# Small attention products in three runs a group, x turned by DMA, LayerNorm of the next group in the slots

## The chip, the core and the metric

One core of a Trainium2 chip runs the whole program. Its engines are TensorE (PE, matrix products into PSUM; its weight loads are shown as PEld), VectorE (DVE), ScalarE (ACT), GpSimd (POOL) and SyncE (SP, which here only issues DMAs). The metric is the device time of one execution in microseconds. Each engine has its own instruction stream; semaphores order them.

## The reference

The input x has 8 x 1024 tokens of 512 numbers. What is computed, cut to what matters:

```python
xn = _layernorm(x)
qkv = xn @ W_qkv + b_qkv            # 16 heads of 32
q, k, v = qkv[:, :, 0] * SCALE, softmax(qkv[:, :, 1], axis=-1), qkv[:, :, 2]
attn = einsum('bnhd,bngd->bnhg', q, k)      # heads against heads, within one token
out = einsum('bnhg,bngd->bnhd', attn, v)
h = gelu(_ternary_linear(xn, w_up))         # 512 -> 2048, input divided by its rms
return x + out + _ternary_linear(h, w_down) # 2048 -> 512, h divided by its rms
```

So attention mixes the 16 heads of each token and no tokens with each other: for each token two products of 16 x 16 by 32. `_ternary_linear` uses weights of -1, 0 and 1 from a threshold over the whole matrix.

## The kernel before, in words

The tokens are worked through in 16 groups of 512, each of four tiles of 128 tokens (`GROUPS`, `TILES`). Group 0 is written out, groups 1 to 14 are a hardware loop (`Fori`), group 15 is written out. In front of them stands a part that is run once: weights are loaded, scaled and turned.

x is kept as a high and a low float16 part (`xs`: two slots, each with both parts), which stand turned, with the channels on the partitions, in `xT` (one buffer for a group). The QKV weights are split the same way, so one projection of one tile (`project`) is 12 products of 128x128 by 128x512 (three of the four combinations of parts, four channel chunks). An up product (`up`) is 8 such products for all 512 tokens of the group, a down product (`down`) 4 for each of eight steps g of each tile.

TensorE's order is written by hand in its `group`. The slots, n = 0 to 3, hold for tile n the projections to k, q and v with four up products between them. Behind the k projection of slot n stand the scores of tile n - 1 (`scores`), and ahead of its v projection the weighting of tile n - 1 (`weigh`). Each of these is a run of 128 products of 32x32 float32: tokens are taken in pairs on the four 32-partition quarters, and `mask` (VectorE) clears what belongs to the other token of a pair. Scores are written to the one PSUM bank `sc`, the output of attention to the one bank `ov`. The down stage follows: four tiles by eight steps, on the two banks `ud`, with `scores(3)`, the turn of the sums of squares (`turn_sums`) and `weigh(3)` in tile 0, and four turns of the next group's x (`turn_x`, eight TensorE transposes each, into the two banks `tp`) in tiles 1 to 3. ScalarE copies each turned tile to `xT` (`x_out`).

The other engines follow in written orders of their own. VectorE, slot by slot: evacuate and shape k, q and v (`k_first`, `k_sum`, `q_first`, `q_turn`, `k_turn`, `v_first`, `v_turn`), low parts and squares of h (`h_parts`, `h_squares`), mask, output turns (`out_turn`, two 32x32-block transposes) and the sum with the residual (`add_x`) of the tile before. In the down stage it does the next group's LayerNorm (`ln_stats`, `ln_var`, `ln_scale`, `normalise`), `sum_squares`, `h_gains` and the four `final`, which evacuate the down products. ScalarE does `k_exp`, `gelu`, `h_hi`, `square`, the copies of x for the residual (`residual`) and the high parts of the next x (`x_hi`). POOL does `k_norm`, the sums of squares (`h_add`), the square roots (`ln_pow`, `h_pow`) and the low parts of x (`x_lo`). SP loads x of the next group (`x_next`, 1 MB) once this group's x is no longer needed, and stores each finished tile.

Waits that matter: `down(s, 1, 0)` waits for `sum_squares`; `down(s, i, 0)` with i of 2 and 3 for `final(s, i - 2)`; `final(s, 0)` stands behind `h_gains`, which waits for `h_pow`; the first up products of a group wait for all four `final` of the one before, and the first projection for its turned tile.

## Time and profile before

| | us |
|---|---|
| median of 3 runs | 1650.67 (1649.95 to 1651.09) |
| the profiled execution, as timed | 1650.12 |
| its span in the trace | 1648.2 |
| one group, from its first projection to the next group's | 99.51 |

The profile has several views. The page gives busy time by engine and the chain that ended last, followed backwards from the last instruction. The table by stretch gives the busy time of each engine between two times. The timeline lists instructions in the order of time: start, duration, engine, line of the kernel, operation, output and input, count, and in brackets the idle time before it with what ended it. A matrix product's duration runs from its start to its end, and products overlap in the pipeline, so what a product costs the stream is read from start to start. Names of what a group reads and writes are those of the memory objects; "region" is the large buffer that most working tiles are cut from.

### The profile page before, as it was taken

Reading aid. Unit: us, or ns where it says so; the run is one execution under the profiler, and the core shown is the slowest. Engines: PE = TensorE matmul, PEld = TensorE weight load, DVE = VectorE, ACT = ScalarE, POOL = GpSimd, SP = SyncE. Lnnn points to the kernel's source line nnn. Section 1 sums busy time; section 2 is a strip of 40 time slices with the busy share of each in tenths; the row PEclk is TensorE's granted clock in tenths of the full one; section 3 lists DMA queues with packets and bytes.
Section 4 is the critical chain, followed back from the end, with each engine's and each line's share of the span. In section 5 each row is a group of like instructions: output and inputs, shape, how many; then the busy total and the mean of one; then the engine's idle time right before and its main releaser. Section 6 shows DMA issues by size and latency. Waiting matters only on the chain.

```text
span 1648.2 us, 54026 instructions
## 1 busy us (share of the span) xinstructions
PE 1605.8 (97%) x23616; PEld 817.6 (50%) x23616; DVE 1050.8 (64%) x1738; ACT 779.6 (47%) x944; POOL 346.0 (21%) x286
## 2 busy tenths in 40 slices
PE   0999999999999999999999999999999999999999
PEld 0655554545545455554545545455554554545454
DVE  6874765747567474774747667475774747657473
ACT  4853645536354452635536354452635536354451
POOL 2112130221312122121221312122121221312120
PEclk9999999999999999999999999999999999999999
DMA  8000000000010000000000010000000000010000
GB/s 324 2 28 27 28 15 21 22 27 28 21 34 2 27 28 27 27 15 15 28 27 28 21 34 2 27 28 28 27 9 21 27 27 28 15 40 2 27 3 27
DMA packets 21285, 49.31 MB, mean 30 GB/s; under 512 B 1488, under 2 KB 1488, under 8 KB 20560
## 3 DMA queue, kind: packets, MB, share of 16 engines
q1 hardware_dynamic: 21072, 45.88, 7.7%
q8 instruction: 205, 3.36, 0.8%
q14 instruction: 8, 0.07, 0.0%
HBM read 29.10 MB, written 16.78 MB: 28 GB/s over the span
## 4 chain that ended last, share of the span: by engine, by line
PE 97%; issue 1%; DVE 1%; ACT 0%; DMA 0%; POOL 0%; DVEq 0%
PE proj L278 30%; PE ud L295 27%; PE ud L334 27%; PE ov L318 5%; PE sc L307 5%; PE tp L265 2%; PE ud L344 0%; PE tp L252 0%; DMA x_next<-in_L_attn_x_dram 0%; ACT wdT L740 0%; DVE xf L514 0%; DVE parts L414 0%; PE sc L252 0%; PE ov L252 0%; DVE stats L472 0%
## 5 line engine op out<-in xcount | busy, mean ns | idle before, releaser
L278 PE MATMUL proj<-wq,xT 128*128 128x512 f16 x2304 | 530.8, 380 | 20.0 <-issue 19.8
L295 PE MATMUL ud<-xT,wuT 128*128 128x512 f16 x2048 | 473.9, 379 | 0.8 <-ACT region L766 0.8
L334 PE MATMUL ud<-wdT,region 128*128 128x512 f16 x2048 | 462.6, 379 | 0.0
L278 PEld LDWEIGHTS proj<-wq,xT 128*128 128x128 f16 x2304 | 221.1, 98 | 284.9 <-issue 26.2
L888 POOL TENSOR_TENSOR region<-region 128x512 f32<-128x512 f32 x112 | 160.3, 1431 | 811.9 <-DVE region L589 811.9
L766 ACT ACTIVATE region<-ud 128x512 f32<-128x512 f32 x256 | 152.7, 597 | 340.1 <-PE ud L295 339.4
L295 PEld LDWEIGHTS ud<-xT,wuT 128*128 128x128 f16 x2048 | 196.3, 98 | 232.9 <-ACT region L766 1.3
L334 PEld LDWEIGHTS ud<-wdT,region 128*128 128x128 f16 x2048 | 195.3, 98 | 217.6
L582 DVE SCALAR_TENSOR_TENSOR region<-region 128x1024 f16<-128x1024 f32 x128 | 156.9, 1226 | 188.4 <-ACT region L779 188.3
L624 DVE SCALAR_TENSOR_TENSOR region<-ud,hn,region 128x512 f32<-128x512 f32 x64 | 48.0, 750 | 247.2 <-PE ud L334 246.7
L520 DVE SCALAR_TENSOR_TENSOR region<-proj,ln,bias 128x512 f32<-128x512 f32 x192 | 141.7, 738 | 88.4 <-PE proj L278 88.3
L779 ACT ACTIVATE region<-region 128x1024 f16<-128x1024 f32 x128 | 135.3, 1057 | 5.0
L772 ACT ACTIVATE region<-region 128x1024 f32<-128x1024 f32 x128 | 133.3, 1041 | 0.0
L746 ACT CAST xs<-xf 128x512 f16<-128x512 f32 x64 | 38.0, 618 | 194.8 <-DVE xf L514 194.8
L878 POOL TENSOR_TENSOR region<-region,kinv 128x512 f32<-128x512 f32 x64 | 67.2, 1050 | 267.4 <-DVE kinv L539 267.4
L784 ACT ACTIVATE region<-region 128x512 f32<-128x512 f32 x64 | 40.4, 631 | 172.3 <-DVE region L531 172.3
L753 ACT COPY xT<-tp 128x1024 f16<-128x1024 f16 x64 | 64.7, 1011 | 111.5 <-PE tp L265 111.5
L873 POOL TENSOR_TENSOR xs<-xf,xs 128x512 f16<-128x512 f32 x64 | 73.4, 1157 | 118.6 <-ACT xs L746 118.6
L318 PEld LDWEIGHTS ov<-region 32*32 32x32 f32 x8192 | 75.3, 104 | 27.1 <-issue 27.1
L307 PEld LDWEIGHTS sc<-region 32*32 32x32 f32 x8192 | 75.2, 104 | 27.1 <-issue 27.1
L589 DVE TENSOR_TENSOR region<-region 128x512 f32<-128x512 f32 x128 | 85.2, 666 | 0.0
L766 ACT ACT_TABLE_LOAD x64 | 82.1, 1283 | 1.1
(101 smaller groups left out, 1200.7 us busy)
## 6 DMA issues: line engine op xcount, KB each, us to landing
x_next<-in_L_attn_x_dram SPq DMA_DIRECT2D x16, 1024.0 KB, 5.2
out_dram<-region SPq DMA_DIRECT2D x64, 256.0 KB, 2.0
region<-in_L_ffn_w_up_dram SPq DMA_DIRECT2D x4, 1024.0 KB, 17.5
region<-in_L_ffn_w_down_dram SPq DMA_DIRECT2D x4, 1024.0 KB, 14.8
region<-in_L_attn_W_qkv_dram SPq DMA_DIRECT2D x4, 768.0 KB, 8.9
bias<-in_L_attn_b_qkv_dram SPq DMA_DIRECT2D x1, 768.0 KB, 12.0
```

Source lines behind the costliest of these rows:

```text
L278: last = pe.matmul(proj[n % 2][:], xT[:, part, c, i * P:(i + 1) * P], wq16[:, wpart, c, col * C:(col + 1) * C], start=(k == 0), stop=(k == ...
L295: last = pe.matmul(ud[f % 2][:], wuT[:, c, f * P:(f + 1) * P], xT[:, part, c, :], start=(c == 0 and part == 0), stop=(c == CC - 1 and part ...
L307: last = pe.matmul(sc[own, n], KT[own, i % 2, n], QT[own, i % 2, n], start=True, stop=True)
L318: last = pe.matmul(ov[own, n], af[own, i % 2, n], VT[own, i % 2, n], start=True, stop=True)
L334: last = pe.matmul(ud[i % 2][:], hT[:, part, f, i * P:(i + 1) * P], wdT[:, f, :], start=(f == 0 and part == 0), stop=(f == FC - 1 and part ...
L520: dve.scalar_tensor_tensor(out=dst, in0=proj[n % 2][:], scalar=gain[:, i:i + 1], in1=bias[:, col], op0=ALU.mult, op1=ALU.add).then_inc(pro ...
L582: dve.scalar_tensor_tensor(out=dst[1], in0=hp, scalar=H_SCALE, in1=dst[0], op0=ALU.mult, op1=ALU.subtract).then_inc(hlo_ready, 1)
L589: dve.tensor_tensor(hpart[:, p % 2], hsq[:, 0], hsq[:, 1], ALU.add).then_inc(hpart_ready, 1)
L766: act.activation(hf[:, p % 2, (f % 2) * GT:(f % 2 + 1) * GT], ud[f % 2][:], ACT.Gelu, scale=1.0 / X_SCALE).then_inc(gelu_done, 1)
L772: act.activation(hsq.rearrange("p a b -> p (a b)"), hf[:, p % 2], ACT.Square).then_inc(hsq_ready, 1)
L779: act.activation(hT[:, 0, 2 * p:2 * p + 2].rearrange("p a b -> p (a b)"), hf[:, p % 2], ACT.Copy, scale=H_SCALE).then_inc(hhi_ready, 1)
L888: pool.tensor_tensor(hacc, hpart[:, 0] if p == 1 else hacc, hpart[:, p % 2], ALU.add).then_inc(hacc_ready, 1)
```

## The change

- Attention. `sc` and `ov` become two banks each, `VT` four tiles. `scores(0)` and `scores(1)` run together in slot 2; `weigh(0)`, `weigh(1)`, `scores(2)` and `scores(3)` run together behind the second step of down tile 0; `weigh(2)` and `weigh(3)` together behind its last step. VectorE's masks, output turns and additions move with them.
- x. The banks `tp` are gone. From group 1 on each tile of x is turned by a DMA transpose that SP issues from `xs` to `xT`, once the last up product and projection of the group have been done; the next two tiles use the same two slots of `xs`. The first group's tiles are turned by TensorE as before, in the banks of `sc`.
- LayerNorm of the next group is done in slots 1 to 3, with the first two normalisations; the other two stand in the down stage. x is loaded two groups ahead, in two halves.
- The residual is loaded from memory by a DMA into `xres` at the group's start; ScalarE's copies are gone.

The diff, cut to its core (the declarations and the first group's functions `x_first` and `x_out` are left out):

```diff
@@ sync @@
+            def turn_x(i):
+                sp.dma_start_transpose(xT[:, :, :, i * P:(i + 1) * P].rearrange("p a c t -> p (a c) t"),
+                                       xs[:, i % 2].rearrange("p a c -> p (a c)")).then_inc(xT_in[i], 16)
+
+            def load_x(g, n):
+                sp.dma_start(x_next[:, 2 * n:2 * n + 2], x_groups[g][:, 2 * n:2 * n + 2]).then_inc(x_loaded[n], 16)
+
-            def group(s, more):
-                if more:
-                    sp.wait_ge(res_ready, 4 * s + 4)
-                    sp.wait_ge(xf_ready, 4 * s + 4)
-                    sp.dma_start(x_next[:], x_groups[s + 1]).then_inc(x_loaded, 16)
+            def group(s, ahead):
...
+                    sp.wait_ge(stored, 64 * s)
+                sp.dma_start(xres[:], x_groups[s]).then_inc(res_in, 16)
+                if ahead >= 1:
+                    sp.wait_ge(proj_done, 12 * s + 12)
+                    sp.wait_ge(up_done, 16 * s + 16)
+                    for n in range(2):
+                        sp.wait_ge(xlo_ready, 2 * (2 * s + n + 3))
+                        if ahead >= 2:
+                            load_x(s + 2, n)
+                        turn_x(2 * n)
+                        turn_x(2 * n + 1)
                 for i in range(TILES):
                     sp.wait_ge(final_ready, 4 * s + i + 1)
                     sp.dma_start(out_tiles[s, i], xres[:, i]).then_inc(stored, 16)
@@ tensor @@
                 if m == 0:
-                    pe.wait_ge(xT_ready, 4 * s + i + 1)
+                    pe.wait_ge(xlo_ready, 4 * s + i + 1)
+                    wait_if_any(pe, xT_in[i], 16 * s)
...
                 if f == 0:
-                    pe.wait_ge(xT_ready, 4 * s + 4)
+                    for i in range(1, TILES):
+                        wait_if_any(pe, xT_in[i], 16 * s)
...
-                wait_if_any(pe, af_ready, 4 * s + i)
+                wait_if_any(pe, af_ready, 4 * s + max(i - 1, 0))
...
-                wait_if_any(pe, o1_ready, 4 * s + i)
+                wait_if_any(pe, o1_ready, 4 * s + max(i - 1, 0))
...
-                    if n >= 1:
-                        scores(s, n - 1)
+                    if n == 2:
+                        scores(s, 0)
+                        scores(s, 1)
...
-                    if n >= 1:
-                        weigh(s, n - 1)
...
                         if i == 0 and g == 1:
+                            weigh(s, 0)
+                            weigh(s, 1)
+                            scores(s, 2)
                             scores(s, 3)
                         if i == 0 and g == 5:
                             turn_sums(s)
                         if i == 0 and g == 7:
+                            weigh(s, 2)
                             weigh(s, 3)
-                        if more and (i, g) in turned:
-                            turn_x(s + 1, turned[i, g])
@@ vector, group @@
                     k_first(s, n)
+                    if n == 2:
+                        mask(s, 0)
                     if n >= 1:
-                        mask(s, n - 1)
                         h_squares(s, 2 * n - 1)
                     k_sum(s, n)
+                    if n == 2:
+                        mask(s, 1)
                     q_first(s, n)
                     q_turn(s, n)
                     k_turn(s, n)
+                    if more and n == 1:
+                        ln_stats(s + 1, 0)
+                        ln_stats(s + 1, 1)
+                    if more and n == 2:
+                        ln_var(s + 1)
                     h_parts(s, 2 * n)
-                    if n >= 1:
-                        out_turn(s, n - 1)
+                    if more and n == 3:
+                        ln_scale(s + 1)
+                        normalise(s + 1, 0)
+                        normalise(s + 1, 1)
                     v_first(s, n)
                     v_turn(s, n)
                     h_squares(s, 2 * n)
-                    if n >= 1:
-                        add_x(s, n - 1)
 
                 h_parts(s, 7)
                 h_squares(s, 7)
                 if more:
-                    ln_stats(s + 1, 0)
+                    normalise(s + 1, 2)
+                mask(s, 2)
                 mask(s, 3)
+                out_turn(s, 0)
                 if more:
-                    ln_stats(s + 1, 1)
-                    ln_var(s + 1)
+                    normalise(s + 1, 3)
+                add_x(s, 0)
+                out_turn(s, 1)
                 sum_squares(s)
                 if more:
-                    ln_scale(s + 1)
                     proj_gains(s + 1)
+                add_x(s, 1)
                 h_gains(s)
                 final(s, 0)
-                if more:
-                    normalise(s + 1, 0)
-                    normalise(s + 1, 1)
+                final(s, 1)
+                out_turn(s, 2)
+                add_x(s, 2)
                 out_turn(s, 3)
-                final(s, 1)
                 add_x(s, 3)
-                if more:
-                    normalise(s + 1, 2)
-                    normalise(s + 1, 3)
                 final(s, 2)
                 final(s, 3)
@@ scalar @@
             def x_hi(g, i):
                 act.wait_ge(xf_ready, 4 * g + i + 1)
-                wait_if_any(act, x_turned, 4 * g + max(i - 1, 0))
+                if i < 2:
+                    wait_if_any(act, xT_in[i + 2], 16 * (g - 1))
+                else:
+                    wait_if_any(act, xT_in[i - 2], 16 * g)
...
-                    if n < 2:
-                        residual(s, 2 * n)
-                        residual(s, 2 * n + 1)
                     gelu(s, 4 * n + 2)
+                    if more and n == 3:
+                        x_hi(s + 1, 0)
+                        x_hi(s + 1, 1)
                     gelu(s, 4 * n + 3)
@@ gpsimd, group @@
                     k_norm(s, n)
+                    if more and n == 2:
+                        ln_pow(s + 1)
                     if n:
                         h_add(s, 2 * n)
+                    if more and n == 3:
+                        x_lo(s + 1, 0)
+                        x_lo(s + 1, 1)
                 h_add(s, 7)
                 if more:
-                    ln_pow(s + 1)
+                    x_lo(s + 1, 2)
+                    x_lo(s + 1, 3)
                 h_pow(s)
-                if more:
-                    for i in range(TILES):
-                        x_lo(s + 1, i)
```

## Rows read from the trace of the kernel before

**Rows 1.** Page: busy time by engine; chain that ended last, by engine

```profile
PE 1605.8 (97%) x23616; PEld 817.6 (50%) x23616; DVE 1050.8 (64%) x1738; ACT 779.6 (47%) x944; POOL 346.0 (21%) x286
...
PE 97%; issue 1%; DVE 1%; ACT 0%; DMA 0%; POOL 0%; DVEq 0%
```

**Rows 2.** Table by stretch: a whole group, then its slots

```profile
core 0: us, PE busy (x) PEld busy (x) DVE busy (x) ACT busy (x) POOL busy (x), PEclk, DMA share, GB/s
753.76:853.27 99.51, 99.29 (x1461) 50.02 (x1460) 63.27 (x107) 46.66 (x56) 21.32 (x17) 1.00 0.07 23
...
753.76:820.39 66.63, 66.63 (x1041) 33.15 (x1040) 48.80 (x71) 36.55 (x44) 11.25 (x10) 1.00 0.06 22
```

**Rows 3.** Timeline of TensorE, part of a slot: start, us, line, count

```profile
785.75 2.75 PE L278 MATMUL proj<-wq,xT 128*128 128x512 f16 x12
788.44 1.29 PE L307 MATMUL sc<-region 32*32 32x32 f32 x128
789.65 1.90 PE L295 MATMUL ud<-xT,wuT 128*128 128x512 f16 x8
791.39 2.75 PE L278 MATMUL proj<-wq,xT 128*128 128x512 f16 x12
793.98 1.89 PE L295 MATMUL ud<-xT,wuT 128*128 128x512 f16 x8
```

**Rows 4.** Timeline of TensorE, down stage and next group's start

```profile
820.39 1.89 PE L334 MATMUL ud<-wdT,region 128*128 128x512 f16 x8
...
835.56 0.61 PE L265 MATMUL tp<-ident,xs 128*128 128x128 f16 x8
836.01 3.62 PE L334 MATMUL ud<-wdT,region 128*128 128x512 f16 x16
...
853.27 2.76 PE L278 MATMUL proj<-wq,xT 128*128 128x512 f16 x12 [0.22 <-issue]
```

**Rows 5.** Weight loads of the score products: all of them; one run

```profile
L307 PEld LDWEIGHTS sc<-region 32*32 32x32 f32 x8192 | 75.2, 104 | 27.1 <-issue 27.1
...
788.43 1.18 PEld L307 LDWEIGHTS sc<-region 32*32 32x32 f32 x128 [0.42 <-issue]
```

**Rows 6.** Page: a DMA queue; DMA issues with size and us to landing

```profile
q1 hardware_dynamic: 21072, 45.88, 7.7%
...
x_next<-in_L_attn_x_dram SPq DMA_DIRECT2D x16, 1024.0 KB, 5.2
out_dram<-region SPq DMA_DIRECT2D x64, 256.0 KB, 2.0
```

**Rows 7.** Timeline of POOL and VectorE, down stage

```profile
820.32 1.65 POOL L888 TENSOR_TENSOR region<-region 128x512 f32<-128x512 f32 x1 [8.43 <-DVE region L589]
...
829.89 1.01 POOL L869 TENSOR_TENSOR hn<-hn,half 128x4 f32<-128x4 f32 x1
...
831.74 0.75 DVE L624 SCALAR_TENSOR_TENSOR region<-ud,hn,region 128x512 f32<-128x512 f32 x1
```

**Rows 8.** Groups by line: lo part, hi part, second transpose of the output

```profile
L873 POOL TENSOR_TENSOR xs<-xf,xs 128x512 f16<-128x512 f32 x64 | 73.4, 1157 | 118.6 <-ACT xs L746 118.6
...
L598 DVE STREAM_TRANSPOSE region<-region 128x512 f32<-128x512 f32 x64 | 45.5, 711 | 2.2
...
L746 ACT CAST xs<-xf 128x512 f16<-128x512 f32 x64 | 38.0, 618 | 194.8 <-DVE xf L514 194.8
```

**Rows 9.** Single records of TensorE's sequencer: count, ns, first and last start

```profile
L302 PEldq EVENT_SEMAPHORE  x1: 51/51/51, 784.5 to 784.5; - x1
...
L201 PEldq EVENT_SEMAPHORE  x1: 51/51/51, 784.6 to 784.6; - x1
...
L292 PEldq ALU_OP  x1: 32/32/32, 789.5 to 789.5; - x1
...
L326 PEldq ALU_OP  x3: 32/32/32, 823.4 to 823.7; - x3
...
L342 PEldq FUSED_REGOPS  x1: 37/37/37, 823.9 to 823.9; - x1
```

More of the change, by code:

```diff
@@ L173, in layer_kernel @@
         wt_out = sem("wt_out")
-        x_loaded = sem("x_loaded")
+        x_loaded = [sem(f"x_loaded{n}") for n in range(2)]
         stored = sem("stored")
@@ L179, in layer_kernel @@
         xf_ready, xhi_ready, xlo_ready = sem("xf_ready"), sem("xhi_ready"), sem("xlo_ready")
-        x_turned, xT_ready, res_ready = sem("x_turned"), sem("xT_ready"), sem("res_ready")
+        x_turned, xT_ready, res_in = sem("x_turned"), sem("xT_ready"), sem("res_in")
+        xT_in = [sem(f"xT_in{i}") for i in range(TILES)]
         proj_done, proj_out = sem("proj_done"), sem("proj_out")
@@ L217, in _ @@
                 sp.dma_start(pre["wdn"][:, c], w_down[c * P:(c + 1) * P, :]).then_inc(wdn_in[c], 16)
[L219 to L223 removed]
+            def turn_x(i):
[4 more added lines that the diff above has]
+            def group(s, ahead):
+                if isinstance(s, int) and s == 0:
+                    sp.wait_ge(wt_out, 32)
+                else:
[4 more added lines that the diff above has]
+                    sp.wait_ge(up_done, 16 * s + 16)
+                    for n in range(2):
+                        sp.wait_ge(xlo_ready, 2 * (2 * s + n + 3))
[3 more added lines that the diff above has]
+                        turn_x(2 * n + 1)
                 for i in range(TILES):
@@ L226, in group @@
                     sp.dma_start(out_tiles[s, i], xres[:, i]).then_inc(stored, 16)
-            group(0, True)
-            with sp.Fori(1, GROUPS - 1) as s:
-                group(s, True)
-            group(GROUPS - 1, False)
+            for n in range(2):
+                sp.wait_ge(xlo_ready, 2 * n + 2)
+                load_x(1, n)
+            group(0, 2)
+            with sp.Fori(1, GROUPS - 2) as s:
+                group(s, 2)
+            group(GROUPS - 2, 1)
+            group(GROUPS - 1, 0)
             sp.wait_ge(stored, 64 * GROUPS)
@@ L264, in turn_x @@
                     for c in range(CC):
-                        last = pe.transpose(tp[i % 2][:, (part * CC + c) * P:(part * CC + c + 1) * P],
+                        last = pe.transpose(x_banks[i % 2][:, (part * CC + c) * P:(part * CC + c + 1) * P],
                                             xs[:, i % 2, part, c * P:(c + 1) * P], ident[:])
@@ L306, in scores @@
                         own = slice(D * q, D * (q + 1))
-                        last = pe.matmul(sc[own, n], KT[own, i % 2, n], QT[own, i % 2, n], start=True, stop=True)
+                        last = pe.matmul(sc[i % 2][own, n], KT[own, i % 2, n], QT[own, i % 2, n], start=True, stop=True)
                 last.then_inc(sc_done, 1)
@@ L317, in weigh @@
                         own = slice(D * q, D * (q + 1))
-                        last = pe.matmul(ov[own, n], af[own, i % 2, n], VT[own, i % 2, n], start=True, stop=True)
+                        last = pe.matmul(ov[i % 2][own, n], af[own, i % 2, n], VT[own, i, n], start=True, stop=True)
                 last.then_inc(av_done, 1)
@@ L468, in ln_stats @@
             def ln_stats(g, pair):
-                dve.wait_ge(x_loaded, 16 * g + 16)
+                dve.wait_ge(x_loaded[pair], 16 * g + 16)
                 for i in range(2 * pair, 2 * pair + 2):
@@ L744, in x_hi, with x_first, x_out @@
                 act.wait_ge(xf_ready, 4 * g + i + 1)
-                wait_if_any(act, x_turned, 4 * g + max(i - 1, 0))
+                if i < 2:
+                    wait_if_any(act, xT_in[i + 2], 16 * (g - 1))
+                else:
+                    wait_if_any(act, xT_in[i - 2], 16 * g)
                 act.copy(xs[:, i % 2, 0], xf[:, i % 2]).then_inc(xhi_ready, 1)
-            def x_out(g, i):
-                if i == 0:
-                    wait_if_any(act, proj_done, 12 * g)
-                    wait_if_any(act, up_done, 16 * g)
-                act.wait_ge(x_turned, 4 * g + i + 1)
-                act.copy(xT[:, :, :, i * P:(i + 1) * P],
-                         tp[i % 2][:].rearrange("p (a c t) -> p a c t", a=2, c=CC)).then_inc(xT_ready, 1)
-            def residual(s, i):
-                if i == 0:
-                    act.wait_ge(x_loaded, 16 * s + 16)
-                    wait_if_any(act, stored, 64 * s)
-                act.copy(xres[:, i], x_next[:, i]).then_inc(res_ready, 1)
+            def x_first(i):
+                act.wait_ge(xf_ready, i + 1)
+                if i >= 2:
+                    act.wait_ge(x_turned, i - 1)
+                act.copy(xs[:, i % 2, 0], xf[:, i % 2]).then_inc(xhi_ready, 1)
+            def x_out(i):
+                act.wait_ge(x_turned, i + 1)
+                act.copy(xT[:, :, :, i * P:(i + 1) * P],
+                         x_banks[i % 2].rearrange("p (a c t) -> p a c t", a=2, c=CC)).then_inc(xT_ready, 1)
             def gelu(s, f):
```

56 lines of the change are left out of this document (23 added, 33 removed).

## Prediction

> **What bounds the kernel now.** I read the chain of waits first: TensorE holds 97% of the span, and no other engine more than 1% [rows 1]. VectorE is busy 64% [rows 1], so work can be added to it as long as nothing waits for it. The table by stretch says the same of one group, the 16th part of the tokens: of 99.51 us TensorE is busy 99.29, 66.63 in the slots (projections and up products) and 32.9 in the down stage, at the full granted clock, 2.4 GHz [rows 2]. So the time is a sum over TensorE's instruction stream, and an edit is worth what it takes out of that stream or puts in as a gap. The timeline of TensorE prices the stream. Twelve 128x512 products take 2.59 us from start to start (791.39 to 793.98), 0.216 each; a group has 400, 86.3 us. The other 13.2 us are eight runs of small products, the turn of the sums, four turns of x, and a gap of 0.22 us at the loop's end [rows 3, 4].
>
> A turn of x costs 0.45 us (835.56 to 836.01) [rows 4]. A run of 128 small products costs 1.32 us: the twelve products before it take 2.69 in place of 2.59 (785.75 to 788.44), and the run itself 1.21 (788.44 to 789.65) [rows 3]. Its weight loads go out in 1.18 us, of which the last lasts 0.10, so 127 steps take 1.08 us, 8.5 ns each [rows 5]. So 1.10 us of a run is products and 0.22 us is going in and out, whatever its length.
>
> **The change part by part, 1: the turns of x.** 32 TensorE transposes leave each of 15 groups (the first group keeps its own): 15 x 4 x 0.45 = 27.0 us off the path. ScalarE also loses the four copies out of PSUM and the four residual copies of a group, POOL nothing.
>
> Four DMA transposes of 256 KB a group take their place. None is in the trace, so I bound one. From below: a store of the same 256 KB lands in 2.0 us [rows 6]. From above: 1024 pieces of 256 bytes, if each cost what a packet costs now. The queue's 21072 packets take 7.7% of 16 engines' span, 0.096 us each [rows 6], so 64 pieces an engine are 6.2 us. The present packets are mostly of 2 KB and more and so pay mainly for bytes, which puts a transpose near the lower end: I take 3 us.
>
> What hides them is the down stage. They may start only when the last up product has read xT (820.39, [rows 4]). SP also waits for the lo parts of tiles 0 and 1. Tile 1's comes at about 824.3: POOL works on the sums to 821.97 [rows 7] and then needs 2 x 1.16 [rows 8]. Behind that wait, in SP's queue, come a load of half of x_next (512 KB, half of 5.2 us [rows 6], so 2.6), transposes 0 and 1, a second wait, a load, transposes 2 and 3, and the stores of the output. With T for one transpose, 0 and 1 have landed at 824.3 + 2.6 + 2T. Tiles 2 and 3 share their slots: ScalarE's copy (0.62) and POOL's subtraction (1.16) [rows 8] follow, then load and two transposes, all landed at about 831.8 + 4T.
>
> Two things are due. (a) POOL now does the square root for the output scale behind the lo parts of tiles 2 and 3. Down tile 2 waits for final 0, which waits for that root. With 32 more products before it and the merged runs (below), down tile 2 starts at about 842.3. Back from there go final 0 (0.75), the root with the small steps behind it (829.89 to 831.74, 1.85), POOL's 1.16, the 0.62 of ScalarE [rows 7, 8] and, as an estimate, 0.2 for handing on: transposes 0 and 1 must have landed by 837.7, so T may be up to 5.4 us. (b) The first up product of the next group is due at about 859.1: T up to 6.8 us. At 3 us both hold, and the transposes cost nothing on the path. If they were exposed, each microsecond of T above 5.4 would cost 2 us a group.
>
> The Trainium skill, page "DMA: Bandwidth & Descriptors", section "Latency and other measured facts", gives transposing DMAs 261 GB/s; by that, as an estimate, 256 KB would move in 1.0 us and the sum would be the same. Its table for a later chip's fast path says of earlier ones that the queue pushes one command per transposed tile; no row here shows what that would cost.
>
> **2: eight runs become three.** The same 1024 small products, in runs of 256, 512 and 256. Five times in and out go: 5 x 0.22 = 1.10 us a group. But the waits between two sets now stand inside a run. A set has two wait instructions of TensorE's sequencer before it. Today these are worked off at 784.5 and 784.6, 3.8 us before the run starts at 788.43, behind queued 512-column products; they cost nothing [rows 9, 3]. Inside a run nothing is queued: the first instruction behind a run shows at 789.5, where the run's last product starts too, and small products need a pair of instructions each 8.5 ns [rows 9, 5]. Sequencer records that stand next to each other lie about 0.11 us apart (three from 823.4 to 823.7, the second one behind them at 823.9) [rows 9]. So a seam costs 0.22 us less the lead of some 0.06 that I estimate from 789.5 against 789.51: 0.16. Net: 5 x (0.22 - 0.16) = 0.3 us a group, 4.8 us in 16. The bounds are a seam that costs nothing (17.6 us gained) and one with a register computation more, 0.34 a seam (9.6 us lost). I take the middle value, since the two wait instructions are there and the lead is small.
>
> **3: waits at the head of a group.** TensorE's first projection waits for the arrival of a transpose and for the lo part, where it waited for one thing. Behind the loop's branch the queue is empty, as the 0.22 us of issue before 853.27 shows [rows 4], so one more costs 0.11 x 15 = 1.7 us; bounds 0 and 3.4. The three more at up 0 stand behind 12 products.
>
> **4: work that moves on VectorE, ScalarE, POOL.** LayerNorm's statistics, its small steps and two of its normalisations go into the slots; one mask, three output turns and three additions leave them. The slots hold 48.80 us of VectorE in 66.63 [rows 2] and lose about as much as they get: nothing. ScalarE does two casts of 0.62 [rows 8] ahead of gelu 15, whose product ends only at 820.39 [rows 4], so gelu 15 is hardly later: nothing. In the down stage VectorE has in one row squares, two normalisations, two masks, two output turns (two transposes each), an addition and the sum of squares, some twelve operations of about 0.7 to 0.8 us (a transpose is 0.71 [rows 8]) from about 822.4 on, so until about 832 or 833; down tile 1 needs the sum at about 835.3, after 32 products, the run of 512 and the run of 256. Slack some 2 us: nothing. The residual is loaded by DMA at the group's start and is used in the down stage, 66 us later: nothing. The two halves of the first load of x gain nothing, as the first projection waits for the scaled weights.
>
> **Sum.** 27.0 + 4.8 - 1.7 = 30.1 us. The profiled execution took 1650.12 us (span 1648.2 and 1.9 around it), so 1620.0 for it. The median of the runs is 0.55 higher: 1620.6.
>
> **Rivals.** A, the forecast: 1620.6, its own range 1612 to 1630.
>
> B, the seams are free. Then only the going in and out counts, 17.6 in place of 4.8: 1608. For it: the wait conditions have long been true. Against it: the sequencer's records behind a run [rows 9]. The Trainium skill's rule ("TensorEngine Tiling (Array Packing)", "Key Properties") is that changing the tiling mode drains TensorE; the trace agrees with 0.22 us a run, and by that rule alone B would be the result.
>
> C, the transposes are slow; it ends on the other side. The place is down tile 2, behind final 0, POOL's root, its lo part of tile 3 and the landing of transpose 1. Price: 15 x 2 x (T - 5.4). At 6.2, my upper bound, 24 us are lost and 1644 is left; from 6.4 on the whole 30 us are gone and it is slower; at T = 8 it is 1620.6 + 78 = 1699. For it: transposing splits rows into pieces far below today's packets, and no row prices that. Against it: the DMA engines' share is 0.06 in the slots [rows 2], so nothing else holds them up.
>
> D, the seams cost 0.34: 1620.6 + 14.4 = 1635. For it: sums for wait values are often computed by a register instruction. Against it: none is seen before today's small runs.
>
> **How the numbers follow.** A 0.56, B 0.09, D 0.09, C 0.26. In C 0.01 is still faster, 0.05 within 0.2% (T near 6.4) and 0.20 slower. So faster 0.75, same 0.05, slower 0.20; 0.2%, some 3 us, is about what a measurement of this kernel can tell from none. Range 1604 to 1665: it has A, B and D and C up to T = 6.9; some 0.19 is left out, nearly all above.
>
> **What would show it.** The tile of x transposes has no rows on TensorE after the first group; a group from first projection to first projection takes 97.5 us; the small runs are three a group, of 2.6, 5.1 and 2.6 us. The table of DMA issues gives T: up to 5.4 and A holds. If TensorE is idle before down tile 2, released by VectorE's final, C holds. If the run of 512 takes 4.6, B; 5.6, D. The forecast is wrong if a fifth wait shows that I gave no cost: the sum of squares, gelu 15, or the branch.

## The result, and the profile after

| | before | after |
|---|---|---|
| median, us | 1650.57 (1649.95 to 1651.09) | 1899.61 (1891.5 to 1904.32) |
| ratio of after to before, 95% | | 1.1504 [1.1464, 1.1544] |
| the profiled execution; its span | 1650.12; 1648.2 | 1898.54; 1896.8 |
| mean granted clock of TensorE | 1.00 | 0.931 |
| a group, mean of the 14 in the loop | 99.25 | 114.9 |

The forecast was 1620.6, faster; it came out 249 us slower than before and above the range. 14 groups cost 15.6 us more each (219), the part up to group 1 13.3 and the last group 16.5.

The page after: busy time by engine, the queue for instructions, the chain by engine, two groups of products, and a DMA issue.

```profile
PE 1665.8 (88%) x23136; PEld 841.6 (44%) x23136; DVE 1092.7 (58%) x1738; ACT 688.8 (36%) x820; POOL 353.2 (19%) x286
...
q8 instruction: 218, 3.57, 0.8%
...
PE 87%; issue 11%; DVE 1%; ACT 0%; DMA 0%; POOL 0%; SPq 0%
...
L329 PE MATMUL sc<-region 32*32 32x32 f32 x8192 | 110.7, 214 | 111.9 <-issue 110.7
...
L340 PE MATMUL ov<-region 32*32 32x32 f32 x8192 | 93.5, 196 | 77.3 <-issue 76.3
...
xT<-xs SPq DMA_TRANSPOSE x60, 5.0
```

Beside [rows 1]: TensorE's chain has lost 10 points to "issue", time in which it waited for nothing that the profile shows. The idle time stands in front of the small products: 110.7 us before the scores, 76.3 before the weighting. The turns of x are gone from TensorE, and no wait of TensorE for a transpose stands in the waits, only ScalarE's, which costs nothing:

```profile
ACT xs L778 <- DMA xT<-xs: 152.0, 15, 11.0
```

TensorE's timeline of one group after; the rows left out are the slots, which run as in [rows 3], and the turn of the sums with 8 down products (940.09 to 942.34).

```profile
855.21 2.75 PE L299 MATMUL proj<-wq,xT 128*128 128x512 f16 x12
...
887.25 2.63 PE L329 MATMUL sc<-region 32*32 32x32 f32 x253
891.45 0.25 PE L329 MATMUL sc<-region 32*32 32x32 f32 x3 [1.57 <-issue]
891.63 1.90 PE L317 MATMUL ud<-xT,wuT 128*128 128x512 f16 x8
...
920.22 2.42 PE L340 MATMUL ov<-region 32*32 32x32 f32 x238
925.17 0.52 PE L340 MATMUL ov<-region 32*32 32x32 f32 x18 [2.53 <-issue]
925.46 1.70 PE L329 MATMUL sc<-region 32*32 32x32 f32 x109
929.94 2.01 PE L329 MATMUL sc<-region 32*32 32x32 f32 x127 [2.78 <-issue]
934.44 0.53 PE L329 MATMUL sc<-region 32*32 32x32 f32 x20 [2.49 <-issue]
934.90 5.35 PE L356 MATMUL ud<-wdT,region 128*128 128x512 f16 x16
...
942.34 2.10 PE L340 MATMUL ov<-region 32*32 32x32 f32 x202
947.12 0.67 PE L340 MATMUL ov<-region 32*32 32x32 f32 x54 [2.67 <-issue]
947.73 22.58 PE L356 MATMUL ud<-wdT,region 128*128 128x512 f16 x96
970.45 2.76 PE L299 MATMUL proj<-wq,xT 128*128 128x512 f16 x12
```

The group takes 115.24 us (855.21 to 970.45); I forecast 97.5. Read from start to start, against the forecast's own terms:

| stretch | took | forecast | more | of it gaps |
|---|---|---|---|---|
| run 1, 887.25 to 891.63 | 4.38 | 2.6 | 1.8 | 1.57 |
| run 2, 920.22 to 934.90 | 14.68 | 5.1 | 9.6 | 2.53 + 2.78 + 2.49 |
| 16 down products, 934.90 to 940.09 | 5.19 | 3.45 | 1.7 | none |
| run 3, 942.34 to 947.73 | 5.39 | 2.6 | 2.8 | 2.67 |
| 96 down products, 947.73 to 970.45 | 22.72 | 20.7 | 2.0 | none |

12.0 us of the 17.9 are gaps. Most of the rest is TensorE's clock, as the table by stretch shows (run 2 and the 16 products behind it; columns as in [rows 2]):

```profile
920.22:934.90 14.68, 6.88 (x513) 6.40 (x513) 4.99 (x5) 1.74 (x3) 7.56 (x5) 0.66 0.44 75
934.90:940.10 5.20, 5.20 (x21) 2.08 (x18) 4.39 (x7) 1.90 (x2) 1.16 (x1) 0.66 0.01 3
```

The granted clock is 0.66 in both, so part of the time at the lower of the two levels (1.2 GHz), with three gaps of 2.5 to 2.8 us in 15 us; in the 96 products it is 0.92. A row of 109 small products takes 1.70 us there (15.6 ns each), where 128 took 1.29 (10.1) in [rows 3].

Where the gaps stand says what they are. A run is made of sets of 128 small products with a wait ahead of each (a seam); no gap of microseconds is at a seam. They are behind small product 253 of run 1, behind 238 of run 2 and then after 18 + 109 = 127 and after 127 more, and behind 202 of run 3. Within run 1 the grid of 128 has another point behind about 126, and that one costs next to nothing: the seam beside it takes 0.30 us here, where a seam without such a point takes 0.155. 128 small products are 256 instructions, a weight load and a product each. And from the last gap of run 2 to that of run 3 stand 20 + 16 + 4 + 8 + 202 = 250 products, 500 instructions and with the 12 waits and register steps between them 512, twice 256. The queue for instructions on the page moves 3.57 MB in 218 packets, 16.4 KB each: 64 bytes for each of 256 instructions. So the grid of the gaps is that of the blocks in which the chip loads TensorE's instructions.

The trace also has the start and the duration of each packet, and the packets of this queue stand beside the gaps one by one:

| gap, until | packet of 16.4 KB | landed before the gap's end by |
|---|---|---|
| 891.45 | 889.08 to 889.96 | 1.49 |
| 925.17 | 922.56 to 923.67 | 1.50 |
| 929.94 | 926.49 to 928.47 | 1.47 |
| 934.44 | 931.96 to 932.99 | 1.45 |
| 947.12 | 944.67 to 945.67 | 1.45 |

In all 75 gaps of over 1 us inside the small runs of groups 1 to 15, a packet of instructions landed 0.8 to 1.6 us before the gap's end (median 1.37). A packet itself lasts 1.03 us in the median. TensorE is waiting for its instructions.

### The profile page after: what moved, and what is told of

Its sections match the earlier page's. It is cut to its first block, busy times and chain, and to the rows that moved or that the text cites. A ratio compares the mean times of both kernels' runs of the same rounds, so it can differ in the third digit from the quotient of the medians.

```text
span 1896.8 us, 52985 instructions
## 1 busy us (share of the span) xinstructions
PE 1665.8 (88%) x23136; PEld 841.6 (44%) x23136; DVE 1092.7 (58%) x1738; ACT 688.8 (36%) x820; POOL 353.2 (19%) x286
## 2 busy tenths in 40 slices
DMA packets 93362, 82.03 MB, mean 43 GB/s; under 512 B 65360, under 2 KB 65360, under 8 KB 92624
## 3 DMA queue, kind: packets, MB, share of 16 engines
q8 instruction: 218, 3.57, 0.8%
## 4 chain that ended last, share of the span: by engine, by line
PE 87%; issue 11%; DVE 1%; ACT 0%; DMA 0%; POOL 0%; SPq 0%
PE proj L299 26%; PE ud L356 26%; PE ud L317 24%; PE sc L329 6%; PE ov L340 5%; PE ud L366 0%; DMA region<-in_L_attn_W_qkv_dram 0%; PE sc L274 0%; PE ov L274 0%; DVE parts L436 0%; ACT wdT L769 0%; DVE xf L536 0%; ACT L795 0%; POOL xs L896 0%; PE sc L285 0%
## 5 line engine op out<-in xcount | busy, mean ns | idle before, releaser
L356 PE MATMUL ud<-wdT,region 128*128 128x512 f16 x2048 | 495.6, 404 | 0.0
L317 PE MATMUL ud<-xT,wuT 128*128 128x512 f16 x2048 | 480.4, 383 | 0.8 <-ACT region L795 0.8
L299 PEld LDWEIGHTS proj<-wq,xT 128*128 128x128 f16 x2304 | 226.0, 98 | 299.4 <-issue 35.1
L356 PEld LDWEIGHTS ud<-wdT,region 128*128 128x128 f16 x2048 | 208.4, 103 | 264.5 <-issue 57.2
L329 PE MATMUL sc<-region 32*32 32x32 f32 x8192 | 110.7, 214 | 111.9 <-issue 110.7
L340 PE MATMUL ov<-region 32*32 32x32 f32 x8192 | 93.5, 196 | 77.3 <-issue 76.3
L329 PEld LDWEIGHTS sc<-region 32*32 32x32 f32 x8192 | 100.1, 125 | 125.8 <-issue 125.5
L340 PEld LDWEIGHTS ov<-region 32*32 32x32 f32 x8192 | 83.4, 106 | 97.1 <-issue 95.1
L596 DVE TENSOR_TENSOR region<-sc,same_token 128x512 f32<-128x512 f32 x64 | 43.9, 686 | 138.5 <-PE sc L329 138.4
L896 POOL TENSOR_TENSOR xs<-xf,xs 128x512 f16<-128x512 f32 x64 | 80.9, 1273 | 156.1 <-ACT xs L778 150.6
```

The source lines that it names most:

```text
L299: last = pe.matmul(proj[n % 2][:], xT[:, part, c, i * P:(i + 1) * P], wq16[:, wpart, c, col * C:(col + 1) * C], start=(k == 0), stop=(k == ...
L317: last = pe.matmul(ud[f % 2][:], wuT[:, c, f * P:(f + 1) * P], xT[:, part, c, :], start=(c == 0 and part == 0), stop=(c == CC - 1 and part ...
L329: last = pe.matmul(sc[i % 2][own, n], KT[own, i % 2, n], QT[own, i % 2, n], start=True, stop=True)
L340: last = pe.matmul(ov[i % 2][own, n], af[own, i % 2, n], VT[own, i, n], start=True, stop=True)
L356: last = pe.matmul(ud[i % 2][:], hT[:, part, f, i * P:(i + 1) * P], wdT[:, f, :], start=(f == 0 and part == 0), stop=(f == FC - 1 and part ...
L896: pool.tensor_tensor(xs[:, i % 2, 1], xf[:, i % 2], xs[:, i % 2, 0], ALU.subtract).then_inc(xlo_ready, 1)
```

## The experiments

Theory F, formed from the grid of the gaps: the instructions of TensorE are loaded in blocks of 256, about one block ahead of use, and a block takes some 4 us to come. 512-column products use up a block in some 128 x 0.216 = 27 us and small ones in 128 x 8.5 ns = 1.1 us, so that two block edges close to each other stall TensorE; and gaps of 2 to 3 us lower its clock. Rival S: the gaps belong to the seams and to the length of a run, where nothing is queued behind a wait. Rival X: the DMA transposes, which fall beside run 2, are at fault. Each experiment is an edit of the kernel after.

**TensorE turns x again, the three runs stay.** Four turns stand in down tiles 1 to 3 as before the change, in the banks of `sc`, with ScalarE's copies; POOL's root goes ahead of the last two low parts. No DMA transposes x; the rest is as after.

```diff
 for i in range(TILES):
     for g in range(PAIRS):
         down(s, i, g)
+        if more and (i, g) in turned:
+            turn_x(turned[i, g], s + 1)
```

> The changed kernel with x turned by TensorE as before (into the score banks, copied by ScalarE) in place of the DMA transposes, and POOL's square root ahead of the lo parts of tiles 2 and 3; attention in three runs. F: the five gaps a group stay, somewhat shorter where a transpose or load used to share the DMA engines with the instruction blocks, and four turns of 0.45 us come back: 1880 to 1925 us. X: without the DMA transposes the gaps go, about 1646 us.

Measured: 1892.02 us, one execution, groups of 112.5 to 116.3, clock 0.931. TensorE's timeline:

```profile
808.71 2.11 PE L337 MATMUL ov<-region 32*32 32x32 f32 x206
813.19 0.90 PE L337 MATMUL ov<-region 32*32 32x32 f32 x49 [2.37 <-issue]
...
817.20 1.99 PE L326 MATMUL sc<-region 32*32 32x32 f32 x127 [2.02 <-issue]
821.21 0.95 PE L326 MATMUL sc<-region 32*32 32x32 f32 x52 [2.02 <-issue]
```

The gaps stand though no transpose runs; X falls as their cause. It may hold a share: TensorE's idle time in front of the small products is 148.5 us here and 187.0 in the kernel after, and the longest packet of instructions took 1.47 us here and 2.10 there. The grid has moved as well, so how much of the difference the DMAs make isn't shown. The first gap of run 2 has moved from behind 238 to behind 206 products: 32 earlier, as many as the four turns have.

**Eight runs again.** The attention goes back to where it stood before (also on VectorE); DMA transposes, LayerNorm in the slots, loads and banks stay as after.

```diff
-if n == 2:
-    scores(s, 0)
-    scores(s, 1)
+if n >= 1:
+    scores(s, n - 1)
...
+if n >= 1:
+    weigh(s, n - 1)
 project(s, n, 2, 2)
...
 if i == 0 and g == 1:
-    weigh(s, 0)
-    weigh(s, 1)
-    scores(s, 2)
     scores(s, 3)
...
 if i == 0 and g == 7:
-    weigh(s, 2)
     weigh(s, 3)
```

> The changed kernel with its attention put back into eight runs of 128 small products a group (slots and down stage, with masks, output turns and additions where the kernel before has them); x is still turned by DMA, LayerNorm still stands in the slots. Theory F (TensorE's instructions come in blocks of 256; a block takes about 3.8 us from the moment it is asked for, the price of the loop's branch, and only about one block is held ahead, so a run of more than 128 small products outruns the supply): no idle time inside the runs, the full clock, a group of 97.6 us and about 1624 us; up to 1640 if the square root behind the lo parts now holds down tile 2, which starts 5 us earlier here. Rival S (the wait instructions between sets stand still inside a run): the same. Rival X (the DMA transposes and the loads beside them hold TensorE up): gaps stay wherever a small run or a down product meets them, over 1700 us.

Measured: 1665.41 us, ratio to before 1.0088 [1.0071, 1.0104], clock 0.997. Undoing the merge of the runs gives back 234 of the 249 us, and no gap of microseconds is left in a small run: the merged runs are the cause. But the time is 41 us above the 1624 expected and 25 above the 1640 that was allowed for a late square root: a group takes 100.2 in the mean, not 97.6. The timeline of the down stage (all engines) shows the wait that took the place:

```profile
923.86 1.22 DVE L601 SCALAR_TENSOR_TENSOR region<-region 128x1024 f16<-128x1024 f32 x1 [1.35 <-ACT region L799]
...
931.71 2.29 DVE L601 SCALAR_TENSOR_TENSOR region<-region 128x1024 f16<-128x1024 f32 x1
...
932.88 3.69 POOL L887 TENSOR_TENSOR xs<-xf,xs 128x512 f16<-128x512 f32 x2
...
938.03 0.66 PE L366 MATMUL ud<-ident,region 128*128 128x128 f32 x4 [1.61 <-POOL region L902]
...
942.29 2.27 POOL L887 TENSOR_TENSOR xs<-xf,xs 128x512 f16<-128x512 f32 x2 [4.32 <-ACT xs L769]
```

The turn of the sums waits 1.61 us for the last sum of squares on POOL (L902, started at 936.53), which stands behind the low parts of two tiles (L887). Those take 3.69 us where the same two take 2.27 at 942.29, and VectorE's L601 beside them takes 2.29 where it takes 1.22 at 923.86, with POOL idle: both take longer when both work on large tiles. In the whole trace this wait is 26.2 us in 15 times.

**The same, with POOL's and VectorE's orders mended.**

```diff
@@ gpsimd, group @@
-                    if more and n == 3:
-                        x_lo(s + 1, 0)
-                        x_lo(s + 1, 1)
                 h_add(s, 7)
                 if more:
+                    x_lo(s + 1, 0)
+                    x_lo(s + 1, 1)
+                h_pow(s)
+                if more:
                     x_lo(s + 1, 2)
                     x_lo(s + 1, 3)
-                h_pow(s)
```

On VectorE mask 3 and the sum of squares also each go ahead of the normalisation that stood before it.

> Run e1 with one thing mended: POOL adds the last sums of squares ahead of the lo parts of x, and takes the output's square root ahead of the lo parts of tiles 2 and 3; VectorE's mask 3 and sum of squares stand ahead of the normalisations that wait for those lo parts. In e1 the turn of the sums waited 1.6 us a group for POOL. Theory: that wait goes, the DMA transposes start some 3 us later and still land 8 us before they are due, so a group takes the 99.3 of before less four turns of 0.45, 97.5 to 97.8 us, and the whole 1622 to 1630 us. Rival: the transposes now come late and TensorE waits at the group's first projection or up product, 1650 or more.

Measured: 1631.12 us (1629.31 to 1632.09), ratio to before 0.9875 [0.9858, 0.9891]; clock 1.0, TensorE 96% of the chain. It beats both kernels, and shows what the other parts of the change are worth: 20.3 us. The timeline, down stage:

```profile
912.48 1.47 PE L329 MATMUL sc<-region 32*32 32x32 f32 x128
...
919.71 0.41 SPq L225 DMA_DIRECT2D x_next<-in_L_attn_x_dram  x1
...
920.88 20.89 PE L356 MATMUL ud<-wdT,region 128*128 128x512 f16 x96
...
926.51 0.62 ACT L768 CAST xs<-xf 128x512 f16<-128x512 f32 x1 [12.89 <-DMA xT<-xs]
...
941.94 2.76 PE L299 MATMUL proj<-wq,xT 128*128 128x512 f16 x12 [0.16 <-issue]
```

The run at 912.48, scores(3), spans 1.47 us where others span 1.29. Transpose 0 releases ScalarE's cast at 926.51, 6.8 us after the issue of the load ahead of it (919.71); transpose 1, issued at 921.45, has landed at 927.30, so the load and two transposes take 7.6 us. The other two are issued from 930.07 on and have landed at 936.94; the first up product, which waits for them, starts at 944.54. All four landed 5.6 to 6.3 us after their issue.

**One down step between the sets of run 2.** No seam is left in it, and each run of it has 128 products. Runs 1 and 3 stay at 256.

```diff
 if i == 0 and g == 1:
     weigh(s, 0)
+if i == 0 and g == 2:
     weigh(s, 1)
+if i == 0 and g == 3:
     scores(s, 2)
+if i == 0 and g == 4:
     scores(s, 3)
```

> The changed kernel with the run of 512 cut into four runs of 128, one down step (four 512-column products, 0.86 us) apart; the two runs of 256 stay. F: 256 instructions now take about 1.10 + 0.22 + 0.86 = 2.2 us, still less than the 3.8 us of a block, so three gaps stay and shrink from about 2.6 to about 1.6 us, now inside runs of 128 or at the 512-column products beside them; the two runs of 256 keep their gaps. Group about 112 us, 1840 to 1870 us. S: no seam is left in these four, so their gaps vanish: group about 105, about 1750 us.

Measured: 1850.09 us, one execution; groups of 109 to 115, clock 0.968.

```profile
910.87 1.33 PE L340 MATMUL ov<-region 32*32 32x32 f32 x128
...
915.62 0.39 PE L340 MATMUL ov<-region 32*32 32x32 f32 x23 [1.43 <-issue]
...
919.38 0.44 PE L329 MATMUL sc<-region 32*32 32x32 f32 x28 [1.32 <-issue]
...
923.96 0.47 PE L329 MATMUL sc<-region 32*32 32x32 f32 x34 [2.24 <-issue]
```

The sets start at 910.87, 913.10, 916.91 and 920.72. Gaps of 1.43, 1.32 and 2.24 us stand inside the last three, each with four 512-column products ahead of it: not at seams, not in long runs. The first set, behind the long slots, has none, and a packet of instructions lands 1.37 to 1.43 us before the end of each gap. From the end of one gap to the end of the next it is 3.76 and 4.58 us here, 4.77 and 4.50 in run 2 of after, 4.01 and 4.01 in the kernel with TensorE's turns, and 3.47 and 5.09 in run 2 of the one with 32 products repeated, below: whatever work stands between two edges, a block comes about every 3.5 to 5 us. S falls.

**Two steps apart.** The sets of runs 2 and 3 with 8 down products between the first four, 16 and 12 before the last two.

```diff
 if i == 0 and g == 1:
     weigh(s, 0)
+if i == 0 and g == 3:
+    weigh(s, 1)
...
 if i == 0 and g == 5:
     turn_sums(s)
+    scores(s, 2)
 if i == 0 and g == 7:
+    scores(s, 3)
+if i == 1 and g == 3:
     weigh(s, 2)
+if i == 1 and g == 6:
     weigh(s, 3)
```

> The changed kernel with the run of 512 cut into four runs of 128 that stand two down steps (eight 512-column products, 1.73 us) apart, weigh(2) and weigh(3) taken apart in down tile 1, the sum of squares ahead of the output turns; only the run of 256 in slot 2 stays. F: 256 instructions now take some 2.9 us against 3.8 of a block: gaps of 0.8 to 0.9 us are left between the four, where one step left 1.4 to 2.2; slot 2 keeps its gap of about 2; down tile 1 waits some 2 us for VectorE's masks. Group 103 to 106 us, 1720 to 1770 us. Rival (a gap needs a long run): none between the four, group about 101.

Measured: 1784.63 us, one execution; groups of 104.8 to 109.7, clock 0.975; above the expected span.

```profile
883.66 0.44 PE L340 MATMUL ov<-region 32*32 32x32 f32 x27 [0.19 <-issue]
...
892.67 0.65 PE L329 MATMUL sc<-region 32*32 32x32 f32 x52 [1.89 <-issue]
894.71 4.96 PE L356 MATMUL ud<-wdT,region 128*128 128x512 f16 x16 [1.39 <-DVE hn L633]
...
905.26 0.91 PE L340 MATMUL ov<-region 32*32 32x32 f32 x83 [1.02 <-issue]
```

The gaps in sets of 128 shrink to 0.19, 1.89 and 1.02, but don't go: the rival that only a long run has gaps falls too. The expected time left out 1.39 us of waiting for VectorE's h_gains (L633) in down tile 1, whose masks now come later, and the lower clock behind the gaps (16 products in 4.89 us behind 894.71).

**Half and a quarter of each set.** Only 64, or 32, of the 128 products of each set are issued, so most of the attention isn't computed; all waits and seams stay.

```diff
-for n in range(OCT):
+for n in range(OCT // 4):        # OCT // 2 in the other kernel
     for q in range(4):
```

> The changed kernel with 32 of 128 small products in each set, so runs of 64, 128 and 64 with all five seams; three quarters of the attention products are left out (the rest of sc and ov keeps old values). F: no run is longer than a block, so no gap of microseconds; group 97.5 - 768 x 0.0086 = 90.9 us, about 1515 us at the full clock; and the seams can be read off: 0.16 us each by my estimate. S: the five seams stand in the runs as before, with 2 to 3 us each, about 1700 us.

> The changed kernel with 64 of 128 small-product instructions in each set: runs of 128, 256 and 128 with all five seams; half of the attention products are left out. Theory F (supply in blocks of 256 instructions, 3.8 us a block): the run of 256 has one gap of 2 to 3 us, the runs of 128 none or one short one: a group of 96 to 98 us, about 1600 us. Rival (a gap belongs to a seam or a bank change): the gaps stay as many as in the changed kernel, 110 us a group.

Measured: a quarter 1549.85 us, clock 1.0, groups of 93.08; a half 1598.88, clock 0.989, groups of 94.5 to 98.2; one execution each. For a quarter the page's queue for instructions and the timeline, for a half the timeline:

```profile
q8 instruction: 18, 0.29, 0.1%
...
871.13 0.65 PE L366 MATMUL ud<-ident,region 128*128 128x128 f32 x4 [1.51 <-POOL region L911]
```

```profile
858.15 1.46 PE L329 MATMUL sc<-region 32*32 32x32 f32 x128
859.54 1.90 PE L317 MATMUL ud<-xT,wuT 128*128 128x512 f16 x8
...
893.30 0.38 PE L329 MATMUL sc<-region 32*32 32x32 f32 x20 [2.32 <-issue]
```

A quarter shows more than it was built for. Its loop has 1385 TensorE instructions a turn by the trace's records (2921 in the kernel after), and in the whole execution only 18 packets of instructions move (218 in the kernel after), none of them between the first and the last jump back: the loop's code stays in place. The jump back takes 0.21 us, where it takes 3.3 to 3.9 in the kernel after. With no block to load, no gap of "issue" is left although there are three seams in run 2; so S falls here too, but whether a run of 128 outruns the supply can't be read from this kernel. What it is above the expected time is waits for POOL and VectorE (1.51, 0.43 and 0.78 us), which have less cover. A half has 1897 instructions a turn and loads ten blocks in each. With it, run 2 has 256 products and one gap of 2.32 us (behind 128 + 108), the runs of 128 have none of microseconds. So the seams are free of the gaps, and the number of instructions in a short time decides. The half also prices a seam: its run 1 has 128 products and one seam and takes 1.39 us (858.15 to 859.54), where 128 without one take 1.21 [rows 3]: 0.18 us. From the last product of the one set to the first of the next it is 0.155 us.

**Repeated products ahead.** 64 products of `scores(1)` in run 1 are issued twice, in a second kernel 32. Nothing changes but the number of instructions ahead of runs 2 and 3: by F the gaps come 64, or 32, small products earlier.

```diff
-for n in range(OCT):
+for n in (*range(again), *range(OCT)):      # again = OCT // 2, or OCT // 4, for scores(s, 1)
```

> The changed kernel with 64 small-product instructions of scores(1) computed twice within the first run, 128 instructions more ahead of everything that follows. Theory F: the gaps stand on the grid of 256 instructions, so in the second run the first gap moves from behind the 238th small product to behind the 174th, in the third run from the 202nd to the 138th, the first run's stays at the 253rd; as many gaps as before, about 1910 us. Rival (the gaps belong to seams, banks or a number of small products in the array): they stay behind the 238th and the 202nd.

> Like e8 with 32 repeated small products in place of 64, so 64 instructions more in each group. e8's repeated products also stand in the first group, which is written out ahead of the loop, so the whole loop body moved on the grid by 128 instructions, and what stands behind the first run by 256, a whole block; that is why its second and third runs looked unchanged. Theory F for this one: loop body moved by 64 instructions, what stands behind the first run by 128: gap of the first run from behind the 253rd small product to behind the 221st, of the second from the 238th to the 174th, of the third from the 202nd to the 138th. Rival (gaps belong to seams, banks or a number of small products): 253, 238, 202.

Measured: with 64, 1968.19 us, groups of some 120, clock 0.917; with 32, 1870.14, groups of some 112.6, clock 0.933. The timelines, 64 and then 32:

```profile
810.46 1.96 PE L329 MATMUL sc<-region 32*32 32x32 f32 x189
814.59 1.27 PE L329 MATMUL sc<-region 32*32 32x32 f32 x128 [2.18 <-issue]
...
849.99 2.69 PE L340 MATMUL ov<-region 32*32 32x32 f32 x238
...
872.21 2.11 PE L340 MATMUL ov<-region 32*32 32x32 f32 x202
```

```profile
826.50 2.98 PE L340 MATMUL ov<-region 32*32 32x32 f32 x256
829.42 2.12 PE L356 MATMUL ud<-wdT,region 128*128 128x512 f16 x9
832.72 18.94 PE L356 MATMUL ud<-wdT,region 128*128 128x512 f16 x87 [1.19 <-issue]
...
883.95 2.23 PE L329 MATMUL sc<-region 32*32 32x32 f32 x221
...
917.20 1.84 PE L340 MATMUL ov<-region 32*32 32x32 f32 x174
```

With 32, run 1 has its gap behind 221 in place of 253, and run 2 behind 174 in place of 238: 32 and 64 earlier, once for the repeats of the group and once more for those of the written-out group 0 ahead of the loop, which shift the loop's body against the grid. I had counted that shift for run 1 and run 2 before this kernel ran. With 64 I had not: there the two together are 128 products, a whole block, so runs 2 and 3 have their gaps where they were, behind 238 and 202, and run 1, which only the 64 of group 0 shift, behind 189 = 253 - 64. My expected 253, 174 and 138 were wrong; the positions fit the grid, which no rival does. The third run with 32 has no gap behind 138 but one of 1.19 us behind the ninth down product after it, 256 + 9 - 138 = 127 products later: the next edge. The edge ahead of it, at 138 less 128 = 10, was reached by the sequencer while the down products before the run were still being worked off, so the block behind 138 was asked for in time: the packet ran from 824.60 to 826.11, before the run began at 826.50; and here one sees that a gap needs no small product behind it, only two edges close to each other.

## Why the prediction was wrong

Part 1, the turns of x, held. TensorE never waits for a transpose. With eight runs the load and two transposes took 7.6 us, so T = (7.6 - 2.6) / 2 = 2.5 us by my own formula, and 3.0 in the group shown of the kernel after (8.5 us); I took 3. Both due times hold. The landing of all four at "831.8 + 4T" is 831.3 by its own terms, which changes nothing. What the turns are worth is shown with eight runs: a group goes from 99.25 to 97.9, 1.3 us less in place of 1.8. 0.18 of the rest is scores(3), 1.47 us long in place of 1.29 (it has an edge of the grid behind product 107, where 0.16 us are lost), some 0.1 the group's end (below); 0.2 are not placed.

Part 3, the head of the group: 0.11 us more than the 0.22 of before was forecast. But the 0.22 of [rows 4] is not a price of each group. In the kernel before, the loop's jump back took 3.3 to 3.9 us in its 13 times, and TensorE lost time behind it only where it took over 3.51, 0.11 us in the mean of the 13; [rows 4] shows the longest. With eight runs and the sums first the mean is 0.20 (0.33 at 941.94). So 0.08 more was found where 0.11 was forecast, but it rests on the jump as much as on the added wait. In the kernel after, the gap is nothing at 855.21, where 96 products at full clock took 20.73 (834.48 to 855.21), and 0.3 at 970.45.

Part 4, the moved work at nothing, held in the kernel after, where nothing waits for it. It is not free by itself: with eight runs the turn of the sums, due earlier there, waited for POOL 15 times, 1.75 us in the mean, and the mended orders made a group 2.2 us shorter. I had said that POOL loses nothing and placed its low parts at 1.16 each; beside VectorE they took 3.69 the two.

Part 2 failed, with the sentence "Inside a run nothing is queued" and the sum "5 x (0.22 - 0.16) = 0.3 us a group". Of its two prices the seam is right: 0.16, against a measured 0.155 to 0.18; the 0.22 for going in and out no run contradicts. What it left out was the supply of instructions: I asked what TensorE's sequencer does between two sets, and not where its instructions come from. That term is 12.0 us of gaps in the group shown, and 5.8 us beside them, most of it for the clock that fell behind them. None of my rivals had it; B and D priced the seam and C the transposes, and the range was built of those.

The trace of before held the hint. The loop's branch in its down stage:

```profile
L393 PEldq COMPARE_BRANCH  x1: 3886/3886/3886, 849.1 to 849.1; - x1
```

TensorE's sequencer spends 3.886 us on a jump back to code that isn't at hand, hidden behind queued down products; I counted the 0.22 us of issue behind it and not the branch. That this time is the loading of code, a quarter of each set shows: where nothing is loaded the same jump takes 0.21 us. With the page's 205 instruction packets of 16.4 KB for a stream of 47 thousand TensorE instructions, some 230 a packet, it points to both numbers that were missing: a block is 256 instructions and costs 3.3 to 3.9 us when it has to be fetched. The Trainium skill, page "Runtime: NRT & Kernel Launch", section "Instruction fetch mechanics", says that instructions come in 16 KiB blocks of 256 and that a taken branch out of the window held forces a fetch; the trace agrees, with 16.4 KB and 3.886 us. It also says that crossing a block is mostly hidden. By that the merged runs would have cost nothing; here it holds for 512-column products and for runs of 128 that stand far apart, and not for runs of 256 and 512 small ones, which stalled 1.6 to 2.8 us at a block's edge.

How far ahead a block is asked for, the packets show in part. In the kernel after, the packet for the next block starts 1.1 to 2.0 us after TensorE resumes at each of the last four gaps (925.17 and 926.49, 929.94 and 931.96, 934.44 and 936.02, 947.12 and 948.20): one block ahead, and not before the one in use has been entered. From its start to TensorE's first product of the new block it is 2.2 to 3.5 us in the 75 gaps. Open are the moment of the request ahead of the packet, what happens in the 1.4 us between landing and use, and why the code of a loop of 1385 instructions stays in place and that of one of 1897 doesn't.

## What to carry to other kernels

Going into a run of small products has a price, but so has feeding it: count TensorE's instructions against time, and keep two block edges (256 instructions, 128 weight-load and product pairs) at least 4 to 5 us apart. Here sets of 128 small products with 24 or more 512-column products between them lost at most 0.53 us at an edge, and with 12, 8 or 4 up to 2.2; a run that merges them saves 0.22 us less a seam and risks 2 to 3 us, and the clock behind it. Count the instructions of a loop's body too: the one of 1385 loaded nothing after its first turn, the one of 1897 ten blocks a turn. Where a profile shows "issue" inside a run, compare the counts between the gaps with 128, and the gaps' ends with the packets of the instruction queue, before looking for a semaphore. When work is moved to a neighbour engine, look at who is queued behind it there: putting the last sum and the root on POOL, and mask 3 and the sum of squares on VectorE, ahead of parts of the next group's x turned a loss of 0.9% into a gain of 1.2%.

## What was not expected of the hardware

- A block of 256 TensorE instructions arrived every 3.5 to 5.1 us (between the ends of successive gaps), some 14 to 20 ns an instruction, where small products use one in 4.25. The packet that brings it lasts only 1.03 us in the median (kernel after).
- Three gaps of 2.5 to 2.8 us in 15 us brought the granted clock to 0.66 in that stretch, and it stayed there for the 16 products behind it (5.19 us in place of 3.45). One gap of 2.32 us alone (a half of each set, at 893.30) left the 16 products behind it at 3.46, and one of 2.33 at 698.96 in the same kernel left them at 5.15.
- VectorE and POOL took longer on large tiles when both worked on them: 1.22 to 2.29 (VectorE), and 2.27 to 3.69 for two (POOL).
- A loop of 1385 TensorE instructions was loaded once and kept, and its jump back took 0.21 us in place of 3.3 to 3.9.
- 60 DMA transposes of 256 KB made some 64 thousand packets under 512 bytes (65360 on the page, 1488 before), and still landed in 5.0 us (median, with a load and another transpose beside them).
